# First inverse transform rebuilt, streamed pieces moved from the scan to two earlier stages, scan steps reordered

## The edit

The first inverse transform is a new function `inverse_modes0`. Its modes are loaded twice, to both halves of the partitions; the tiles hold four channels (16 per image) and are copied by VectorE and ScalarE in turn; the squares are summed by TensorE into `sums` and no longer reduced on VectorE; the image's sums are taken in the next image's step (1). The warm-up multiplications and the memsets on GpSimd are gone.

The streaming leaves the scan. Of 16-column pieces, 8 per half image go to `point_rows` (VectorE computes) and 4 to `select_points` (GpSimd computes, SyncE moves them; the stage's own stores go from SyncE to ScalarE, and `nrm` has one buffer in place of two). In the scan's step `e2` moves ahead of `length`, and `den` behind the update of `num`.

```diff
 # inverse_modes0 (new), core
+    def modes(b):                      # SyncE, issued ahead of the load of chunk 3 of image b-1
+        for h in range(2):
+            sp.dma_start(zx[h * kr:(h + 1) * kr, ...], zd[b]).then_inc(s_z, 16)
+    # TensorE
+    for n in range(NQ):                # 16 tiles
+        pe.wait_ge(s_vused[j], b * (NQ // 2) + n // 2 + 1)
+        for k in range(2):
+            for h in range(2):
+                last = nc.tensor.matmul(fp[:, 2 * j + h, k * W:(k + 1) * W], zv[rows, :, 4 * n + 2 * k + h], km[rows, :], ...)
+        last.then_inc(s_vp, 1)
+        if n == 2 and not first:
+            squares(b - 1, NP - 1)     # 8 matmuls of sq by share, into sums
+    ...                                # chunks as before, squares(b, wc - 1) behind chunk wc
+    # VectorE
+    for n in range(0, NQ, 2):
+        dve.wait_ge(s_vp, b * NQ + n + 2)
+        nc.vector.tensor_copy(*evict(n)).then_inc(s_vused[0], 1)
+        if n == 4 and not first:
+            totals(b - 1)              # 2 reduce_sum of acc (128x2048), 2 of sums
+    # ScalarE: for n in range(1, NQ, 2): evict(n); finish(b - 1); then per chunk 4 stores and the square
 # point_rows
+    for b in range(B):                 # SyncE; points(0), points(1) are issued first
+        for n in range(b * NPC, (b + 1) * NPC):      # NPC = 16 per image
+            if n >= 4:
+                sp.wait_ge(s_xs[n % 4], 16 * (n // 4))
+            sp.dma_start(xt[:, n % 4, :], piece(x3, n)).then_inc(s_xt[n % 4], 16)
+            if n >= 2:
+                store(n - 2)
+        if b + 2 < B:
+            points(b + 2)
+    # VectorE, per piece (128x1024); per image also s1 and s0
+    nc.vector.tensor_tensor(v, v, s1, ALU.mult).then_inc(s_mul, 1)
+    dve.wait_ge(s_mul, n + 1)
+    nc.vector.tensor_tensor(v, v, s0, ALU.subtract).then_inc(s_out, 1)
 # select_points, GpSimd
     for b in range(B):
         if b + 1 < B:
             gather_rows(b + 1)
+        stream(b)                      # s1, s0 and 8 pieces, as above on GpSimd
         pool.wait_ge(s_bi, b + 1)
 # coherent_scan, VectorE
+    dve.wait_ge(s_ch, c + 3)
+    nc.vector.tensor_scalar(e2, e1, r, None, ALU.mult).then_inc(s_ch, 1)
     dve.wait_ge(s_root, step + 1)
     nc.vector.tensor_scalar(length, root, ar, CSA_EPS, ALU.mult, ALU.add).then_inc(s_ch, 1)
-    dve.wait_ge(s_ch, c + 3)
-    nc.vector.tensor_scalar(e2, e1, r, None, ALU.mult).then_inc(s_ch, 1)
     ...
     nc.vector.tensor_scalar(d, e2, inverse, None, ALU.mult).then_inc(s_ch, 1)
-    nc.vector.tensor_scalar(den, e1, inverse, mxe[:, j, k:k + 1], ALU.mult, ALU.add).then_inc(s_ch, 1)
     nc.vector.scalar_tensor_tensor(num[:, o, :], num[:, i, :], d, mbt[:, j, k, :], ALU.mult, ALU.add).then_inc(s_num, 1)
+    nc.vector.tensor_scalar(den, e1, inverse, mxe[:, j, k:k + 1], ALU.mult, ALU.add).then_inc(s_ch, 1)
     dve.wait_ge(s_ch, c + 8)
     nc.vector.reciprocal(rs[:, o:o + 1], den).then_inc(s_rs, 1)
```

More of the change, by code:

```diff
@@ L26 @@
 WARM = 4
+PIECE = 16
+EARLY = 8
 NPTS = 64 * 64
@@ L1660, in _, with point_rows @@
                 act.wait_ge(s_store, 32 * B)
-def point_rows(nc, B, x3, stats, eye, ft):
+def point_rows(nc, B, x3, stats, eye, ft, out):
     NT = NPTS // P
+    W0 = NPTS // C
+    NPC = 2 * EARLY
     with ExitStack() as ctx:
@@ L1679, in point_rows, with piece @@
         s_store = [m.sem(f"store{j}") for j in range(2)]
+        s_row, s_sc, s_mul, s_out = m.sem("row"), m.sem("sc"), m.sem("mul"), m.sem("out")
+        s_xt = [m.sem(f"xt{j}") for j in range(4)]
+        s_xs = [m.sem(f"xs{j}") for j in range(4)]
+        def piece(t, n):
+            b, r, i = n // NPC, n % NPC // EARLY, n % EARLY
+            return t[b, r * P:(r + 1) * P, W0 + i * PIECE:W0 + (i + 1) * PIECE, :].rearrange("p w c -> p (w c)")
         with nc.Block() as block:
@@ L1689, in _, with points @@
                                      allow_slow_non_contiguous=True).then_inc(s_const, 16)
-                for b in range(B):
+                sp.dma_start(srow[:, :, :, :].rearrange("p b q c -> p (b q c)"), spread(stats, [[1, B * 2 * C]])).then_inc(s_row, 16)
+                def points(b):
                     if b >= 2:
@@ L1694, in _, with store @@
                                  x3[b, :, 0:NPTS // C, :].rearrange("(r p) w c -> p r (w c)", p=P)).then_inc(s_x[b % 2], 16)
+                def store(n):
+                    sp.wait_ge(s_out, n + 1)
+                    sp.dma_start(piece(out, n), xt[:, n % 4, :]).then_inc(s_xs[n % 4], 16)
+                for b in range(min(B, 2)):
+                    points(b)
+                for b in range(B):
[7 more added lines that the diff above has]
+                        points(b + 2)
+                for n in range(B * NPC - 2, B * NPC):
+                    store(n)
+                for j in range(4):
+                    sp.wait_ge(s_xs[j], 16 * len(range(j, B * NPC, 4)))
             @block.tensor
@@ L1741, in select_points @@
     SQ = TM - 6
+    LATE = 1
+    W0 = NPTS // C + EARLY * PIECE
+    NR = (W - W0) // PIECE
+    NPC = 2 * NR
     with ExitStack() as ctx:
@@ L1759, in select_points @@
         s_g = [[m.sem(f"g{j}_{k}") for k in range(NT // KC)] for j in range(2)]
-        s_cx, s_mb = m.sem("cx"), m.sem("mb")
-        s_mn = [m.sem(f"mn{j}") for j in range(2)]
+        s_cx, s_mb = [m.sem(f"cx{j}") for j in range(2)], m.sem("mb")
+        s_mn = m.sem("mn")
         s_sq, s_root, s_rn, s_nrm = m.sem("sq"), m.sem("root"), m.sem("rn"), m.sem("nrm")
@@ L1764, in select_points, with piece @@
         s_top, s_bi, s_ch, s_g2, s_mbs = m.sem("top"), m.sem("bi"), m.sem("ch"), m.sem("g2"), m.sem("mbs")
+        s_row, s_sc, s_mul, s_out = m.sem("row"), m.sem("sc"), m.sem("mul"), m.sem("out")
+        s_xt = [m.sem(f"xt{j}") for j in range(4)]
+        s_xs = [m.sem(f"xs{j}") for j in range(4)]
+        def piece(t, n):
+            b, r, i = n // NPC, n % NPC // NR, n % NR
+            return t[b, r * P:(r + 1) * P, W0 + i * PIECE:W0 + (i + 1) * PIECE, :].rearrange("p w c -> p (w c)")
         ftf = ft.rearrange("b n h -> (b n) h")
@@ L1772, in _, with store @@
                 sp.dma_start(idx0[:, TM:NT], ctx_idx.rearrange("(t p) -> p t", p=P), allow_slow_non_contiguous=True).then_inc(s_const, 16)
-                for b in range(B):
-                    for k in range(TM // KC, NT // KC):
-                        sp.wait_ge(s_g[b % 2][k], 16 * KC * (b // 2 + 1))
-                    sp.dma_start(cx[b].rearrange("(t p) h -> p t h", p=P), rows[:, b % 2, TM:NT, :]).then_inc(s_cx, 16)
-                    sp.wait_ge(s_nrm, b + 1)
-                    sp.dma_start(mn[b].rearrange("(t p) h -> p t h", p=P), nrm[:, b % 2, 0:TM, :]).then_inc(s_mn[b % 2], 16)
-                    sp.wait_ge(s_mbs, b + 1)
-                    sp.dma_start(mb[b].rearrange("(t p) h -> p t h", p=P), best[:, :, :]).then_inc(s_mb, 16)
-                    sp.dma_start(mx[b].rearrange("(t p) -> p t", p=P), mxo[:, :],
-                                 allow_slow_non_contiguous=True).then_inc(s_mb, 16)
-                sp.wait_ge(s_cx, 16 * B)
-                for j in range(min(B, 2)):
-                    sp.wait_ge(s_mn[j], 16 * len(range(j, B, 2)))
-                sp.wait_ge(s_mb, 32 * B)
+                sp.dma_start(srow[:, :, :, :].rearrange("p b q c -> p (b q c)"), spread(stats, [[1, B * 2 * C]])).then_inc(s_row, 16)
+                def store(n):
+                    sp.wait_ge(s_out, n + 1)
+                    sp.dma_start(piece(out, n), xt[:, n % 4, :]).then_inc(s_xs[n % 4], 16)
+                for n in range(B * NPC):
+                    if n >= 4:
+                        sp.wait_ge(s_xs[n % 4], 16 * (n // 4))
+                    sp.dma_start(xt[:, n % 4, :], piece(x3, n)).then_inc(s_xt[n % 4], 16)
+                    if n >= 2:
+                        store(n - 2)
+                for n in range(B * NPC - 2, B * NPC):
+                    store(n)
+                for j in range(4):
+                    sp.wait_ge(s_xs[j], 16 * len(range(j, B * NPC, 4)))
             @block.gpsimd
@@ L1791, in gather_rows @@
                     if b >= 2:
-                        pool.wait_ge(s_cx, 16 * (b - 1))
+                        pool.wait_ge(s_cx[b % 2], 16 * (b // 2))
                         pool.wait_ge(s_nrm, b - 1)
@@ L1797, in gather_rows, with stream @@
                                                 bass.IndirectOffsetOnAxis(ap=idx[:, i:i + 1], axis=0)).then_inc(s_g[b % 2][i // KC], 16)
+                def stream(b):
+                    r, mean = srow[:, b, 1, :], srow[:, b, 0, :]
+                    rb = bass.AP(r.tensor, r.offset, [r.ap[0], [0, PIECE], r.ap[1]])
+                    mb_ = bass.AP(mean.tensor, mean.offset, [mean.ap[0], [0, PIECE], mean.ap[1]])
+                    if b:
+                        pool.wait_ge(s_out, b * NPC)
+                    nc.gpsimd.tensor_scalar(s1[:, :, :], rb, 1.0, None, ALU.add)
+                    nc.gpsimd.tensor_tensor(s0[:, :, :], rb, mb_, ALU.mult).then_inc(s_sc, 1)
```

(14 more changed lines are left out.)

595 lines of the change are left out of this document (285 added, 310 removed).

## What the kernel has to compute

```python
x = x + _L0_conv_ref(_gn(x), ...)   # 2-D FFT, 32x32 modes mixed over channels, inverse FFT, relu(res + out)
x = x + _L1_conv_ref(_gn(x), ...)   # windowed attention on half the channels, FFT amplitude/phase on the other
x = x + _L2_conv_ref(_gn(x), ...)   # 16x16 modes, inverse FFT
x = x + _L3_conv_ref(_gn(x), ...)   # below
```

## Where the time went without the edit

| | us |
|---|---|
| median of 3 runs | 16800.19 |
| profiled execution, its span | 16804.66, 16802.8 |
| TensorE, VectorE, ScalarE, GpSimd busy | 11088.8, 10013.7, 7575.7, 4997.8 |

### Profiler output for the unedited kernel

How to read it: one execution, slowest core, us unless ns; L and a number is a source line. 1 busy time by engine, 2 the same in 40 slices (tenths; PEclk the granted TensorE clock), 3 DMA queues, 4 the chain that set the end, 5 groups by cost and what they waited for, 6 DMA issues and landing times. The chain is left out here.

```text
span 16802.8 us, 300175 instructions
## 1 busy us (share of the span) xinstructions
PE 11088.8 (66%) x108290; PEld 8292.1 (49%) x108290; DVE 10013.7 (60%) x19866; ACT 7575.7 (45%) x13362; POOL 4997.8 (30%) x3239
## 2 busy tenths in 40 slices
PE   8695555999999997999999899867769400000002
PEld 3493332777777776888888788532234100000001
DVE  3114555777777776666666433244436799777773
ACT  5212232777777775555555422443345211444450
POOL 0003333555555553111111255200023599000001
PEclk9757777999999998999999999988889755555555
DMA  6675555111111111000101299978854455000007
GB/s 261 165 139 179 180 170 159 38 40 40 40 40 40 41 38 49 41 41 41 61 41 43 96 363 364 325 257 348 364 172 101 132 200 198 11 11 11 11 10 282
DMA packets 1261454, 2160.29 MB, mean 129 GB/s; under 512 B 95602, under 2 KB 938690, under 8 KB 1169090
## 3 DMA queue, kind: packets, MB, share of 16 engines
q1 hardware_dynamic: 874274, 1638.03, 29.5%
q10 hardware_dynamic: 365344, 446.77, 8.1%
q0 software_dynamic: 20608, 58.22, 1.2%
HBM read 1352.70 MB, written 790.14 MB: 128 GB/s over the span
## 5 line engine op out<-in xcount | busy, mean ns | idle before, releaser
L1008 POOL TENSOR_TENSOR la_s<-la_s,la_mx 128x512 f32<-128x512 f32 x2048 | 2093.0, 1043 | 1567.5 <-DVE la_mx L967 1567.1
L2162 PE MATMUL fp_tp<-fp_idn,fp_f 128*128 128x128 f32 x512 | 90.4, 351 | 3498.8 <-DMA fp_f<-ft 3481.9
L2162 PEld LDWEIGHTS fp_tp<-fp_idn,fp_f 128*128 128x128 f32 x512 | 81.3, 186 | 3508.5 <-issue 3292.3
L1047 ACT ACTIVATE la_et<-la_pt 128x512 f32<-128x512 f32 x2048 | 1120.1, 598 | 825.0 <-PE la_pt L879 824.8
L879 PE MATMUL la_pt<-la_idn,la_s 128*128 128x128 f32 x8192 | 1172.0, 288 | 285.5 <-issue 197.9
L2034 ACT ACTIVATE cs_junk<-cs_num 8x256 f32<-8x256 f32 x1024 | 425.9, 416 | 1847.6 <-DVE cs_num L2097 1611.6
L967 DVE TENSOR_REDUCE la_mx<-la_s 128x16 f32<-128x1024 f32 x1024 | 1243.1, 1214 | 17.7
L959 DVE TENSOR_TENSOR la_s<-la_ps,la_post 128x2048 f32<-128x2048 f32 x512 | 1168.0, 2281 | 29.8 <-PE la_ps L865 29.1
L879 PEld LDWEIGHTS la_pt<-la_idn,la_s 128*128 128x128 f32 x8192 | 919.3, 145 | 401.1 <-issue 299.0
L1172 PE MATMUL gm_xp<-gm_fws,gm_y 128*128 128x258 f32 x4096 | 961.0, 388 | 52.4 <-ACT gm_ri L1245 52.4
L1409 POOL TENSOR_SCALAR gm_zi<-gm_t 128x1024 f32<-128x1024 f32 x64 | 177.4, 2772 | 2560.6 <-DVE gm_t L1393 2560.6
(11 more groups left out here) (270 smaller groups left out, 28407.9 us busy)
## 6 DMA issues: line engine op xcount, KB each, us to landing
f_xt<-in_x SPq DMA_DIRECT2D x128, 1024.0 KB, 8.4
i_xr<-in_x SPq DMA_DIRECT2D x64, 2048.0 KB, 8.3
x<-pj_o SPq DMA_DIRECT2D x64, 2048.0 KB, 10.2
f_xt<-x SPq DMA_DIRECT2D x128, 1024.0 KB, 13.8
i_xr<-x SPq DMA_DIRECT2D x64, 2048.0 KB, 14.3
x<-i_xo ACTq DMA_DIRECT2D x64, 2048.0 KB, 14.5
cs_xt<-x SPq DMA_DIRECT2D x96, 1024.0 KB, 6.7
out<-cs_xt SPq DMA_DIRECT2D x96, 1024.0 KB, 4.8
```

What stands on the lines that cost most here:

```text
L1008: nc.gpsimd.tensor_tensor(sv, sv, mb, ALU.subtract).then_inc(s_sub, 1)
L1047: nc.scalar.activation(et[:, k % RT].rearrange("p h n -> p (h n)"), t_bank(S, i)[:, :, :].rearrange("p h n -> p (h n)"), ACT.Exp).then_inc ...
```

## Measured

Faster: a run takes 3.2% less time than it did.

The changed kernel takes 16256.67 us (16254.55 to 16263.63) against 16800.69 in the same session: ratio 0.9676, 95% interval 0.9659 to 0.9692. The forecast of 16125 was 132 short of it; the range of 15880 to 16400 holds it. The profiled execution took 16263.63, 541 less than the one of before.

The account below looks back on a forecast made before the run. No engine was taken as busy throughout, so stages were read singly: scan -660, point rows +375, selection +25, first transform -415, sum -675 from a median of 16800.19 us; forecast 16125, range 15880 to 16400.

Parts of the forecast that it names:

- Scan, streaming gone: Scan: without streaming, all 64 batches take 38.8 us each, 2485 us in place of 3204, -720.
- Scan, the reordered step: Scan: the new instruction order lengthens each step by 0.06 us, +60 over 960 steps.
- VectorE takes the bound from ScalarE: Scan step: `length` is ready 0.14 us later than the root, so VectorE sets the step, 2.24 us.
- the dot product at S+0.75: Scan step: the dot product starts 0.75 us behind S, the start of the update of `num`, where before 0.50.
- Rival 1: Scan: the reordering gains, the dot product's chain staying inside ScalarE's time; -80 for +60, 15985 us; chance 0.17.
- First transform, pause: First inverse transform: VectorE's pause between two images' adds falls from 76.6 to 36 us, ends 28 and 45.
- Five more tiles in step with TensorE and ScalarE, E+32: First transform's pause: after the sums at E+26, five tiles are emptied by 32 us behind E, the last add.
- First transform, body: First inverse transform: an image's stretch of adds falls from 121 to 110 us, with 7 for the second load.
- Point rows: Point rows: streaming 134 MB there, DMA-bound, adds 375 us, 561 in all.
- rival 4: Point rows: bound by turn-around, not bandwidth; 848 us for the stage, 16410 in all; chance 0.16.
- Selection: Selection: GpSimd's additions are hidden in its idle time; 0 to +80 us, taken +25.
- Rival 2: First inverse transform: runs at the DMA's pace, 114 + 8 us a period, 15935 us; chance 0.12.

Follow-up runs that it names:

- e1: The changed kernel with the scan's steps put back to the order of before, nothing streaming there: 16157.43 us, ratio 0.9612.
- e5: e1 with six 8x1 memsets of an unread tile on VectorE ahead of the scan's loop: 16115.63 us, ratio 0.959.
- e8: The changed kernel with 12 pieces per image beside the point rows in place of 16, and 12 beside the selection in place of 8: 16143.44 us, ratio 0.9609.
- e4: The changed kernel with the image's sums moved behind the next image's first chunk and the statistics behind its fourth: 16232.41 us, ratio 0.9656.
- e10: The changed kernel with e2, e6, e8, e4 (statistics behind the second chunk) and the last chunk's stores on SyncE joined: 15770.4 us, ratio 0.9382.
- e9: The changed kernel with only one of the two loads of modes made from the second image on: 16199.3 us, ratio 0.9638.
- e6: The changed kernel with the next image's loads of modes ahead of the third chunk's load in place of the fourth's: 16194.06 us, ratio 0.9637.
- e3: The changed kernel with an image's two loads of modes made into one load of 4 MB to 128 partitions: 16732.44 us, ratio 0.9958.
- e11: The changed kernel without the third of the pieces that streams beside the selection, and without its additions on GpSimd: 16279.92 us, ratio 0.9686.
- e2: The changed kernel with only `den` moved back ahead of the update of `num` in the scan step: 16055.32 us, ratio 0.9549.

## Afterwards

### Why the forecast held, and where its terms did not

The total is nearer than its parts, and that is luck: 133 too much gain in the first transform and 131 in the scan stand against 18 and 9 too much cost in selection and point rows and 101 us in the attention that no step spoke of. Without the attention the time would have come out some 230 above the forecast, still in the range.

- **Scan, streaming gone: right.** With the old order (e1) the ordinary step is 2.18 again and no update is blocked. The scan is then 2587 and not 2485: 44 more in long steps than the kernel before would have at its rate, which e5 ties to the code's place, and 39 more in the stall behind the loop's turn, which moved with that place in e5 and e8. The rest was not traced.
- **Scan, the reordered step: right in kind, too small.** "VectorE takes the bound from ScalarE" is what the rows show, at 2.31 and not 2.24. The term that failed is the dot product at S+0.75: it starts at S+0.83, 0.14 behind the start of the reciprocal where 0.07 was taken from another pair of operations; all later gaps came as written. 960 x 0.13 = 125 in place of 60. The other 70 or so are mostly long steps and the stall behind the turn, which no row of before pointed to: there the long steps were 6 us in 872. With the same scan code elsewhere (e8) 46 us of them are gone. Rival 1 was half there: `e2` early alone gains its 0.08, but `den` takes it back.
- **First transform, pause: 47 for 36.** "Five more tiles in step with TensorE and ScalarE, E+32" failed: the last pairs of tiles take 2.7 to 3.5 us each, 13 us from the sums to the statistics in place of 6, and tile 4 came at E+22 and not E+16, since TensorE first sums the last squares (3.35 us), which ScalarE delivers late. With the sums moved away the pause is 38.2 (e4), with ScalarE's stores moved as well 33.3 in e10 (1733.36 to 1766.64). With seven pauses between eight images that is some 77 of the 133.
- **First transform, body: 117 for 110.** The second load was put at 7 and is 10 (e9); and both stand in front of the first chunk's stores (e6, e9, e3), which makes VectorE wait 36 us for the third chunk. The forecast had the longer issue, but counted TensorE's new sums of squares as busy time alone: in program order they pass the issue on, nearly us for us (e6, e9). How much of the remaining 3 to 4 us per image is theirs was not traced.
- **Point rows: right.** 552 for 561, DMA share 0.99; rival 4 did not come. The parts of the sum were less right: 386 GB/s with 27 us for a DMA that is not always full, where the rows show a full DMA at 366 GB/s.
- **Selection: right.** Hidden (e11); the expected waits behind GpSimd are there (1591 ns for 162) without cost. "20 us to spare" per image is near too: 19 more in e8 cost 5 (38 / 8).
- **Rival 2** (period 122) fell in the change; e10 comes to 140.

That the attention's 101 us have the same cause as the scan's gaps is argued from like signs (the same code in another place, `instruction` packets at each pause); no run tests it. In all twelve experiments the attention took 3474 to 3487 us, and 36 of the 101 are not traced at all.

### What to carry to other kernels

An operation moved in front of a chain costs nearly its whole latency on an in-order engine once it takes up the slack there (`den`: 0.21 of 0.26 us); count the slack step by step, and move only what fits into it (`e2`, not `den`). A load costs the stores behind it its own landing time: issue it where the DMA stands still. Before a change is judged by a per cent or less, look for its gain in stages that it did not touch: with its code unchanged but elsewhere, the scan moved by some 31 us (e5) and 46 (e8) here, and the untouched attention by 101, for a cause that no run shows.

### What the runs showed of the hardware

- VectorE stalls 0.1 to 0.34 us once in 128 instructions, always at the same instructions of a loop; whether it costs depends on what it falls on (e1 to e5: 51 us to 0 by six idle instructions; e2 to e10: 77.6 to 75.4 a pair). The traces have `instruction` packets of 8 KB beside the scan, one more per pass in the changed kernel than in e8, and of 16 KB at TensorE's pauses in the attention.
- `length` starts 0.32 us behind the root's start in e2, where VectorE comes to it from `e2` without idle time, and 0.40 in e1, where VectorE had stood idle for 0.27. That an engine which already stands waiting starts later is one reading; no run separates it from others.
- A store's issue holds up its engine while a load of another queue is under way: ScalarE stood 32.4 us behind 4 MB (22.3 behind 2 MB, e9; 91.9 behind the slow load of e3).
- Loads into 64 partitions moved some 200 GB/s with the DMA engines 0.94 to 1.00 busy, where the transfers of the point rows moved 366. The Trainium skill (SBUF — State Buffer, Door 1: The DMA port swizzle) puts such a load at about 218 GB/s at most, and a second one beside it (Can I just issue two DMAs to hit both halves?) at 6% more; the rows have 195 with one behind the other and 216 with both at once, 11% more.
